# A post-norm decoder layer with product-key experts: expert units cut into halves of four rows, key search spread over the MLP, and biases added by DMA

## The chip, the cores and the metric

The kernel runs on one core of a Trainium2 chip. TensorE (PE) multiplies matrices, VectorE (DVE), ScalarE (ACT) and GpSimd (POOL) work element by element, SyncE (SP) and POOL start DMAs. The metric is the device time of one execution of the whole program, in microseconds; lower is better. All data is float32.

## The reference, cut to what matters

Input `x` is 8 x 512 x 512 (batch, tokens, features), the context 8 x 120 x 512. Each batch is independent:

```python
x = layernorm(x + self_attention(x))           # 16 heads of 32, rotary, causal, bias bo
x = layernorm(x + cross_attention(ctx, x))     # the queries are x, keys and values the 120 context rows
x = layernorm(x + ffn(x))

def ffn(x):
    q   = (x @ Wq.T) as 2 sides x 4 heads x 64
    sim = q . keys                              # 128 keys for each side and head
    top 8 of each side, 64 sums of pairs, top 8 of those: 8 experts per head, 32 per token
    w   = silu(x . down_embed[expert]) * softmax(score)
    mlp = (silu(x @ Wg.T) * (x @ Wu.T)) @ Wd.T  # inner width 2048
    return mlp + sum of w * up_embed[expert]
```

## The kernel before

A batch has 4 tiles of 128 tokens (`TT`), features are 4 blocks of 128 (`CC`). Every engine has one instruction stream, written out by hand and looped over the 8 batches; semaphores join the streams. A batch runs through: the first projections and rotary parts ("start"), 16 self-attention units (4 head groups x 4 tiles), the output projection with its norms ("out"), 4 cross-attention units, the second output projection with its norms and the expert queries ("last"), and the MLP.

**MLP.** 16 chunks of 128 inner features. `gate_up` (L603) is 8 matmuls of 512 columns, `down` (L613) 4; the profile counts each as two. PE runs `gate_up(k)`, then `down(k-1)`. ACT takes `silu` of the gate (L895), DVE's `hidden` (L1178, L1182) multiplies it by the other side; `down(k)` waits for `hidden(k)`. Two buffers alternate, so PE can be about one chunk ahead. The last `down` of a batch stands in the start of the next one. The weights pass through a ring of six 512 KB pieces that SP loads.

**Experts.** `route` (L1027) is the key search of one tile on DVE: top-8 searches and the index list `idx`. `gather` (L1305, its DMA at L1315) on POOL fetches one row of 4 KB for each of 128 tokens, a down and an up half side by side, into one of 16 slots of `rowsG`. The 128 gathers of a batch are 16 units of 8 (4 heads x 4 tiles). A "wide" unit is worked so: `product` (L1072) multiplies four down halves by `x2` in one DVE instruction, ACT sums them one by one (`expert_sums`, L733) and takes their `silu`, `weigh` (L1093) multiplies by the softmax weight, and `add_row` (L1106) adds one weighted up half to `y3`; each second add frees two slots through `rows_used`, for which the gathers wait in order. A "narrow" unit uses `dot` (L1083), one DVE instruction for a row, and an `Exp` on ACT.

**The plan.** The expert work is a list of steps, cut up by tables (L74 to L82). Units 0 to 8 are stepped through in the MLP, beside chunks 4 to 15 by `MLP_STEPS`; chunks 0 to 3 hold the four key searches. The 119 steps left are "deferred": the next batch does them at 39 places in its start, attention and last part (`START`, `BESIDE_SELF`, ...). A wide unit q has 11 steps (`wide_step`, L1124): both halves of the product of unit q+1, the weigh of q, eight adds of q. After the last batch the up halves left over are added by PE (L716 on).

**Biases.** POOL adds the output biases `bo` and `bo2` to the residual `xres` in four instructions each (L1331, L1337), ahead of the deferred gathers in its own stream.

**Rotary.** `rope_parts` (L937) leaves a sine part in SBUF, SP sends it through two DMAs that swap neighbouring partitions (`swap`, L285), and `rope_sum` (L949) adds it once it has landed. In the start, SP's first two swaps stand behind the load of ring piece 5, which waits for the last `down` (L316 to L325).

## Time and profile before

| | us |
|---|---|
| median of 3 runs (lowest, highest) | 3942.07 (3933.58, 3950.62) |
| the profiled execution, its own time | 3943.4 |
| its span, first to last instruction | 3941.7 |
| mean granted TensorE clock | 0.891 |

Every batch repeats the same pattern, so one batch in the middle is read stage by stage. The span excludes only 1.7 us around the program. A "wait" row tells which engine and line sat idle, and whose result ended the idle time; the same idle time can be seen from several engines. A window's row gives the stretch (us from the span's start), its length, the busy us and instruction count of PE, PEld, DVE, ACT and POOL in turn, the granted TensorE clock, the busy share of the 16 DMA engines and GB/s.

### The profile page before, as it was taken

Reading aid. Unit: us, or ns where it says so; the run is one execution under the profiler, and the core shown is the slowest. Engines: PE = TensorE matmul, PEld = TensorE weight load, DVE = VectorE, ACT = ScalarE, POOL = GpSimd, SP = SyncE. Lnnn points to the kernel's source line nnn. Section 1 sums busy time; section 2 is a strip of 40 time slices with the busy share of each in tenths; the row PEclk is TensorE's granted clock in tenths of the full one; section 3 lists DMA queues with packets and bytes.
Section 4 is the critical chain, followed back from the end, with each engine's and each line's share of the span. In section 5 each row is a group of like instructions: output and inputs, shape, how many; then the busy total and the mean of one; then the engine's idle time right before and its main releaser. Section 6 shows DMA issues by size and latency. Waiting matters only on the chain.

```text
span 3941.7 us, 47809 instructions
## 1 busy us (share of the span) xinstructions
PE 3108.7 (79%) x14384; PEld 1621.7 (41%) x14384; DVE 2573.2 (65%) x5477; ACT 1438.4 (36%) x4520; POOL 1185.9 (30%) x1125
## 2 busy tenths in 40 slices
PE   8897778967889679876789768896788967889654
PEld 4552345423553235532355324552345423553221
DVE  3475667846687567865678557784667856687543
ACT  4522254322642225432352324522254322642221
POOL 1014422244123442234321333214422234123332
PEclk9998898978989889998899889898899978999777
DMA  3136744567346773366554665446753567346653
GB/s 121 51 143 247 271 164 136 201 235 282 118 144 240 259 251 130 135 249 245 212 166 166 219 253 201 148 155 240 264 177 133 201 233 281 123 144 240 218 203 139
DMA packets 214264, 762.39 MB, mean 193 GB/s; under 512 B 25424, under 2 KB 26832, under 8 KB 211920
## 3 DMA queue, kind: packets, MB, share of 16 engines
q0 software_dynamic: 150016, 545.33, 39.1%
q1 hardware_dynamic: 63952, 213.55, 15.2%
q8 instruction: 132, 2.16, 0.2%
q14 instruction: 164, 1.34, 0.1%
HBM read 733.61 MB, written 8.39 MB: 188 GB/s over the span
## 4 chain that ended last, share of the span: by engine, by line
DVE 32%; PE 25%; DMA 16%; issue 14%; ACT 6%; POOL 6%; SPq 1%; DVEq 0%; POOLq 0%; ACTq 0%
DMA rowsG<-table_dram,idx 13%; DVE y L1117 13%; POOL rowsG L1315 6%; PE S L405 5%; PE T L495 4%; PE M L397 4%; DVE rowsG L1081 4%; ACT vp L797 3%; DMA swapped<-sined 3%; DVE top1i L1036 2%; PE S L451 2%; PE T L397 2%; ACT vp L788 2%; DVE top L1034 1%; PE S L471 1%
## 5 line engine op out<-in xcount | busy, mean ns | idle before, releaser
L1315 POOL DMA_INDIRECT rowsG<-table_dram,idx x1024 | 1071.8, 1047 | 2143.9 <-DVE y L1117 1502.7
L620 PE MATMUL S<-ring,qT 128*128 128x512 f32 x1024 | 603.2, 744 | 451.9 <-DVE qT L1182 451.9
L1081 DVE TENSOR_TENSOR rowsG<-rowsG,x 128x2048 f32<-128x2048 f32 x172 | 392.8, 2291 | 744.6 <-DMA rowsG<-table_dram,idx 744.4
L740 ACT ACTIVATE rowsG<-rowsG 128x512 f32<-128x512 f32 x688 | 423.8, 617 | 1010.0 <-DVE rowsG L1081 1009.4
L1117 DVE SCALAR_TENSOR_TENSOR y<-rowsG,gall,y 128x512 f32<-128x512 f32 x944 | 744.7, 789 | 27.0
L620 PEld LDWEIGHTS S<-ring,qT 128*128 128x128 f32 x1024 | 240.5, 243 | 803.6 <-DVE qT L1182 451.5
L609 PE MATMUL T<-actT,ring 128*128 128x512 f32 x1024 | 450.7, 593 | 0.0
L495 PE MATMUL T<-identf,vp 128*128 128x128 f32 (+1 forms) x1792 | 294.0, 305 | 164.7 <-ACT vp L788 93.2
L731 ACT ACTIVATE pT<-T 128x512 f32<-128x512 f32 (+3 forms) x512 | 264.9, 558 | 213.4 <-PE T L495 213.1
L495 PEld LDWEIGHTS T<-identf,vp 128*128 128x128 f32 (+1 forms) x1792 | 222.7, 155 | 243.3 <-issue 203.2
L788 ACT ACTIVATE vp<-S,nmax 128x256 f32<-128x256 f32 (+3 forms) x512 | 262.9, 535 | 111.6 <-DVE nmax L959 111.5
L959 DVE TENSOR_REDUCE nmax<-S 128x2 f32<-128x1024 f32 (+3 forms) x256 | 199.1, 819 | 154.5 <-PE S L454 154.5
L609 PEld LDWEIGHTS T<-actT,ring 128*128 128x128 f32 x1024 | 194.0, 190 | 243.1 <-issue 242.2
L1089 DVE CUSTOM_DVE_ANT_0 rowsG<-rowsG,x 128x512 f32<-128x512 f32 x336 | 218.0, 690 | 22.4 <-issue 20.8
L609 PE MATMUL M<-actT,ring 128*128 128x512 f32 x512 | 230.2, 592 | 0.0
L609 PE MATMUL O<-actT,ring 128*128 128x512 f32 x512 | 230.2, 592 | 0.0
L797 ACT ACTIVATE vp<-S,nmax 128x120 f32<-128x120 f32 x512 | 175.8, 411 | 15.2 <-DVE nmax L965 15.2
L405 PE MATMUL S<-ring,xT 128*128 128x512 f32 x384 | 180.2, 624 | 0.0
L397 PE MATMUL M<-xT,ring 128*128 128x512 f32 x320 | 156.2, 611 | 4.3 <-issue 4.3
L397 PE MATMUL T<-actT,ring 128*128 128x128 f32 (+1 forms) x768 | 124.9, 316 | 34.2 <-ACT actT L731 27.9
L609 PEld LDWEIGHTS O<-actT,ring 128*128 128x128 f32 x512 | 97.3, 190 | 123.2 <-issue 123.2
L609 PEld LDWEIGHTS M<-actT,ring 128*128 128x128 f32 x512 | 97.3, 190 | 122.5 <-issue 122.5
(152 smaller groups left out, 3741.6 us busy)
## 6 DMA issues: line engine op xcount, KB each, us to landing
ring<-pieces_dram SPq DMA_DIRECT2D x336, 512.0 KB, 5.0
swapped<-sined SPq DMA_DIRECT2D x128, 128.0 KB, 3.1
rowsG<-table_dram,idx POOLq DMA_INDIRECT x1024, 6.4
xT<-x_feat_dram SPq DMA_DIRECT2D x8, 1024.0 KB, 6.6
xres<-x_tok_dram SPq DMA_DIRECT2D x8, 1024.0 KB, 8.7
out_dram<-y POOLq DMA_DIRECT2D x32, 256.0 KB, 3.6
ctxT<-ctx_feat_dram SPq DMA_DIRECT2D x8, 240.0 KB, 8.6
bo_all<-rows_dram SPq DMA_DIRECT2D x2, 256.0 KB, 5.6
```

The lines of the kernel that those rows point to most:

```text
L397: last = mm(dst[:, columns], lhsT=w[:, c, (j % 2) * P:(j % 2 + 1) * P], rhs=rhs[:, c, columns], start=(c == 0), stop=(c == CC - 1))
L405: last = mm(dst.rearrange("p (s f) -> p s f", s=2), lhsT=lhs[:, c, columns], rhs=w[:, c], start=(c == 0), stop=(c == CC - 1))
L495: last = nc.tensor.transpose(T[0:size, bank, dst:dst + P], prob[:, hh, k * size:(k + 1) * size], identf[:, :])
L609: last = mm(gu_banks[k % 2][side], lhsT=w[:, c, (k % 2) * P:(k % 2 + 1) * P], rhs=actT[:, c, :], start=(c == 0), stop=(c == CC - 1))
L620: last = mm(accs[t], lhsT=hid[k % 2][:, t * P:(t + 1) * P], rhs=w, start=(k == 0), stop=(k == CHUNKS - 1))
L731: return nc.scalar.activation(dst, src, ACT.Identity, bias=bias, scale=scale)
L740: last = nc.scalar.activation(row, row, ACT.Identity, accum_out=dots[:, t, h * TOPK + e:h * TOPK + e + 1])
L788: last = nc.scalar.activation(prob[:, hh, 0:width], S[:, hh, 0:width], ACT.Exp, bias=nmax[:, u % 2, hh:hh + 1], accum_out=rsum[:, g % 2, t ...
L797: last = nc.scalar.activation(prob[:, hh, t * LKV:(t + 1) * LKV], S[:, hh, t * LKV:(t + 1) * LKV], ACT.Exp, bias=nmax[:, u % 2, hh * TT + ...
L1081: v.tensor_tensor(rows_, rows_, bc(x2[:, t, :], 1, [P, TOPK // 2, D]), ALU.mult).then_inc(prod_ready, 1)
L1117: ins = v.scalar_tensor_tensor(out=y3[:, t, :], in0=rowsG[:, g % SLOTS, D:EROW], scalar=gall[:, t, column:column + 1], in1=base, op0=ALU.m ...
L1315: g.indirect_dma_start(out=rowsG[:, n % SLOTS, :], out_offset=None, in_=table, in_offset=bass.IndirectOffsetOnAxis(ap=idx[:, t, e:e + 1], ...
```

## The change

Four edits. The wide unit is worked in halves of four rows: 12 steps in place of 11, each half being the product of the following half, four adds, and the weigh of the following half (`weigh_half`); ACT takes `silu` for four rows at a time. The key searches of tiles 0 to 3 stand in chunks 0, 1, 5 and 9, expert steps run from chunk 2 on, and softmax weights are made for two tiles at a time, in chunks 2 and 10. The tables of deferred steps are rewritten (120 steps: start 28 to 24, self-attention 26 to 39, out 10 to 8, cross-attention 38 to 30, last 17 to 19), and `rope_sum` calls go to later places on DVE. The biases are added by two DMAs that accumulate into `xres`, 1 MB each, issued by POOL; DVE waits for the whole of each. Units 0 to 8 are still the ones done in the MLP. The core of the diff:

```diff
-WIDE_STEPS = TOPK + 3
+HALF = TOPK // 2
+WIDE_STEPS = 2 * (HALF + 2)
 NARROW_STEPS = 2 * TOPK + 2
 NOW_UNITS = 9
 WIDE = NOW_UNITS + 1
 NOW_STEPS = NOW_UNITS * WIDE_STEPS
 NOW = NOW_UNITS * TOPK
 ALL_STEPS = WIDE * WIDE_STEPS + (EUNITS - WIDE) * NARROW_STEPS
-MLP_STEPS = [4, 8] + [9] * 8 + [8, 7]
-assert len(MLP_STEPS) == CHUNKS - TT and sum(MLP_STEPS) == NOW_STEPS
-
-START = (4, 3, 0, 7, 7, 5, 2)
-BESIDE_SELF = (2, 1, 2, 1, 2, 1, 2, 1, 2, 1, 2, 1, 3, 2, 2, 1)
-BESIDE_OUT = (2, 3, 2, 3)
-BESIDE_CROSS = (8, 0, 5, 5, 5, 5, 5, 5)
-BESIDE_LAST = (3, 3, 3, 8)
+SILUS = 2 * WIDE + EUNITS - WIDE
+ROUTES = (0, 1, 5, 9)
+WEIGHTS_AT = (2, 10)
+MLP_STEPS = [0, 0, 6, 10, 10, 0, 10, 10, 10, 0, 10, 10, 10, 10, 8, 4]
+assert len(MLP_STEPS) == CHUNKS and sum(MLP_STEPS) == NOW_STEPS
+
+START = (4, 3, 2, 5, 5, 4, 1)
+BESIDE_SELF = (3, 2, 2, 2) * 3 + (4, 3, 3, 2)
+BESIDE_OUT = (2, 2, 2, 2)
+BESIDE_CROSS = (6, 0, 4, 4, 4, 4, 4, 4)
+BESIDE_LAST = (3, 3, 3, 10)
...
     q, s = unit_of(n)
-    done = s - 3 if q < WIDE else s - TOPK - 2
-    return q * TOPK + max(0, done) // 2 * 2
+    if q < WIDE:
+        half, s = divmod(s, HALF + 2)
+        return q * TOPK + half * HALF + min(HALF, max(0, s - 1)) // 2 * 2
+    return q * TOPK + max(0, s - TOPK - 2) // 2 * 2
...
                     q, s = unit_of(n)
-                    if q + 1 < WIDE and s < 2:
-                        expert_sums(b, q + 1, s)
-                        if s == 1:
-                            expert_silu(b, q + 1)
+                    if q < WIDE and s % (HALF + 2) == 0:
+                        following = 2 * q + s // (HALF + 2) + 1
+                        if following < 2 * WIDE:
+                            expert_sums(b, following // 2, following % 2)
+                            expert_silu(b, following // 2, following % 2)
...
-                    if k == TT - 1:
-                        act.wait_ge(shifted_ready, at(b, TT, TT))
-                        nc.scalar.activation(expo[:, :, :, :], expo[:, :, :, :], ACT.Exp).then_inc(expo_ready, 1)
-                    if k == TT:
+                    for pair in range(2):
+                        if k == ROUTES[2 * pair + 1]:
+                            act.wait_ge(shifted_ready, at(b, TT, 2 * pair + 2))
+                            two = expo[:, 2 * pair:2 * pair + 2, :, :]
+                            nc.scalar.activation(two, two, ACT.Exp).then_inc(expo_ready, 1)
+                    if k == WEIGHTS_AT[0]:
                         expert_sums(b, 0, 0)
-                        expert_sums(b, 0, 1)
-                        expert_silu(b, 0)
-                    if k >= TT:
-                        beside_expert(b, mlp_steps(k))
+                        expert_silu(b, 0, 0)
+                    beside_expert(b, mlp_steps(k))
...
-                    dve.wait_ge(xb_ready if n < TT else xb2_ready, at(b, TT, t + 1))
+                    dve.wait_ge(xb_ready if n < TT else xb2_ready, at(b, 16, 16))
...
+            def route_weights(b, pair):
+
+                tiles = slice(2 * pair, 2 * pair + 2)
+                dve.wait_ge(expo_ready, at(b, 2, pair + 1))
...
+                rows_ = rowsG[:, first:first + HALF, 0:D]
+                v.tensor_tensor(rows_, rows_, bc(x2[:, t, :], 1, [P, HALF, D]), ALU.mult).then_inc(prod_ready, 1)
...
+            def weigh_half(b, q, half):
+
+                t, h = divmod(q, EH)
+                part = slice(h * TOPK + half * HALF, h * TOPK + (half + 1) * HALF)
+                dve.wait_ge(silu_ready, at(b, SILUS, 2 * q + half + 1))
+                link(v.tensor_tensor(gall[:, t, part], act_out[:, t, part], soft[:, t, part], ALU.mult))
...
             def wide_step(b, q, s):
-                if s < 2 and q + 1 < WIDE:
-                    product(b, q + 1, s)
-                elif s < 2:
-                    dot(b, q + 1, s)
-                elif s == 2:
-                    weigh(b, q, True)
+                half, s = divmod(s, HALF + 2)
+                following = 2 * q + half + 1
+                if s == 0 and following < 2 * WIDE:
+                    product(b, following // 2, following % 2)
+                elif s == 0:
+                    dot(b, WIDE, 0)
+                elif s <= HALF:
+                    add_row(b, q, half * HALF + s - 1)
+                elif following < 2 * WIDE:
+                    weigh_half(b, following // 2, following % 2)
                 else:
-                    add_row(b, q, s - 3)
+                    dot(b, WIDE, 1)
...
                 rope_parts(b, 1)
-                rope_sum(b, 0)
                 beside(2)
                 if not first:
                     add_mlp(b - 1, rows_left(deferred_steps(3)[0]))
+                rope_sum(b, 0)
                 rope_sum(b, 1)
                 for place in range(3, 6):
                     beside(place)
                 rope_parts(b, 2)
                 beside(6)
-                rope_sum(b, 2)
...
                         divide(b, g - 1)
-                        if g < CC - 1:
-                            rope_sum(b, 2 * g + 2)
                     if i == 1 and g < CC - 1:
                         rope_parts(b, 2 * g + 3)
-                    if i == 2 and g < CC - 1:
+                        rope_sum(b, 2 * g + 2)
+                    if i == 3 and g < CC - 1:
...
-                    if k < TT:
-                        route(b, k)
-                    if k == TT:
+                    if k in ROUTES:
+                        route(b, ROUTES.index(k))
+                    if k == WEIGHTS_AT[0]:
                         product(b, 0, 0)
-                        product(b, 0, 1)
-                        route_weights(b)
-                    if k >= TT:
-                        for n in mlp_steps(k):
-                            expert_step(b, n)
+                    if k in WEIGHTS_AT:
+                        route_weights(b, WEIGHTS_AT.index(k))
+                    if k == WEIGHTS_AT[0]:
+                        weigh_half(b, 0, 0)
+                    for n in mlp_steps(k):
+                        expert_step(b, n)
                     hidden(b, k)
...
+            for h in range(2 * NOW_UNITS + 1, 2 * NOW_UNITS + 4):
+                product(NB - 1, h // 2, h % 2)
...
+            def add_bias(bias, done):
+
+                pool.sem_inc(pool_gate, 1)
+                pool.dma_start(xres[:, :, :], bias[:, :].unsqueeze(1).to_broadcast([P, TT, D]),
+                               accum_op=ALU.add).then_inc(done, 16)
...
                 pool.wait_ge(x_in, at(b, 16, 16))
-                for t in range(TT):
-                    g.tensor_tensor(xres[:, t, :], xres[:, t, :], bo_all[:, :], ALU.add).then_inc(xb_ready, 1)
+                add_bias(bo_all, xb_ready)
                 if not first:
                     for place in range(FIRST_OUT + 2):
                         deferred(b, place)
-                for t in range(TT):
-                    pool.wait_ge(xt_done, at(b, 2 * TT, t + 1))
-                    g.tensor_tensor(xres[:, t, :], xres[:, t, :], bo2_all[:, :], ALU.add).then_inc(xb2_ready, 1)
+                pool.wait_ge(xt_done, at(b, 2 * TT, TT))
+                add_bias(bo2_all, xb2_ready)
```

## Rows read from the trace of the kernel before

**Rows 1.** The page: busy time of PE and PEld; the chain by engine

```profile
PE 3108.7 (79%) x14384; PEld 1621.7 (41%) x14384; DVE 2573.2 (65%) x5477; ACT 1438.4 (36%) x4520; POOL 1185.9 (30%) x1125
...
DVE 32%; PE 25%; DMA 16%; issue 14%; ACT 6%; POOL 6%; SPq 1%; DVEq 0%; POOLq 0%; ACTq 0%
```

**Rows 2.** Windows by stage: MLP, start, self, out, cross, last

```profile
1651.70:1891.30 239.60, 180.47 (x378) 77.10 (x377) 149.36 (x302) 67.26 (x192) 87.78 (x86) 0.88 0.67 242
1891.30:1933.50 42.20, 30.90 (x81) 13.15 (x79) 31.00 (x55) 3.66 (x6) 25.23 (x23) 0.93 0.84 293
1933.50:2017.10 83.60, 75.07 (x753) 46.74 (x754) 55.32 (x104) 59.88 (x186) 9.98 (x10) 0.95 0.34 117
2017.10:2044.10 27.00, 24.84 (x134) 15.57 (x133) 21.13 (x59) 3.65 (x6) 9.06 (x8) 1.00 0.51 162
2044.10:2085.00 40.90, 28.67 (x223) 19.04 (x224) 37.21 (x78) 32.53 (x150) 12.90 (x12) 0.83 0.58 203
2085.00:2125.30 40.30, 37.96 (x223) 26.38 (x221) 32.02 (x101) 9.16 (x15) 1.64 (x3) 0.96 0.17 58
```

**Rows 3.** Waits, whole span: us in total, times, longest us

```profile
POOL rowsG L1315 <- DVE y L1117: 1502.7, 161, 39.7
...
DVE rowsG L1081 <- DMA rowsG<-table_dram,idx: 744.4, 140, 15.0
PE S L620 <- DVE qT L1182: 451.9, 71, 11.9
```

**Rows 4.** Timeline of PE in the MLP: start, us, instruction, [idle before]

```profile
1668.98 7.03 PE L609 MATMUL T<-actT,ring 128*128 128x512 f32 x16
...
1679.28 3.60 PE L609 MATMUL O<-actT,ring 128*128 128x512 f32 x8
...
1754.99 6.44 PE L620 MATMUL S<-ring,qT 128*128 128x512 f32 x8 [10.12 <-DVE qT L1182]
```

**Rows 5.** Timeline of DVE in the MLP: hidden, product, weigh, adds

```profile
1660.92 0.69 DVE L1182 TENSOR_TENSOR qT<-qT,T 128x512 f32<-128x512 f32 x1
...
1672.28 0.69 DVE L1182 TENSOR_TENSOR qT<-qT,M 128x512 f32<-128x512 f32 x1
...
1790.38 2.29 DVE L1081 TENSOR_TENSOR rowsG<-rowsG,x 128x2048 f32<-128x2048 f32 x1 [2.69 <-DMA rowsG<-table_dram,idx]
1792.58 0.16 DVE L1103 TENSOR_TENSOR gall<-act_out,soft 128x8 f32<-128x8 f32 x1
...
1808.17 2.29 DVE L1081 TENSOR_TENSOR rowsG<-rowsG,x 128x2048 f32<-128x2048 f32 x1 [8.36 <-DMA rowsG<-table_dram,idx]
...
1818.79 6.29 DVE L1117 SCALAR_TENSOR_TENSOR y<-rowsG,gall,y 128x512 f32<-128x512 f32 x8
```

**Rows 6.** Gathers: a unit's last issue on POOL; min/median/max of issue (ns); landing

```profile
1805.37 0.99 POOL L1315 DMA_INDIRECT rowsG<-table_dram,idx  x1 [0.30 <-issue]
...
L1315 POOL DMA_INDIRECT rowsG<-table_dram,idx x1024: 984/990/1531, 247.6 to 3907.4; - x171
...
DMA to landing us min/median/max: 4.2/6.4/13.4
```

**Rows 7.** Windows of 10 us in the MLP, columns as in rows 2

```profile
1670.00:1680.00 10.00, 10.00 (x25) 4.40 (x24) 9.38 (x42) 0.60 (x1) 7.70 (x8) 1.00 1.02 409
...
1760.00:1770.00 10.00, 8.29 (x19) 3.36 (x17) 2.40 (x2) 2.56 (x8) 2.66 (x3) 0.97 0.95 348
```

**Rows 8.** Timelines of DVE and POOL in the start

```profile
1897.62 7.03 DVE L1117 SCALAR_TENSOR_TENSOR y<-rowsG,gall,y 128x512 f32<-128x512 f32 x3
...
1932.88 0.69 DVE L953 TENSOR_TENSOR qT<-qT,swapped 128x512 f32<-128x512 f32 x1 [4.14 <-DMA swapped<-sined]
...
1897.58 4.93 POOL L1331 TENSOR_TENSOR xres<-xres,bo_all 128x512 f32<-128x512 f32 x4
```

**Rows 9.** The page, DMA issues: out<-in, count, size, median us to landing

```profile
swapped<-sined SPq DMA_DIRECT2D x128, 128.0 KB, 3.1
...
xres<-x_tok_dram SPq DMA_DIRECT2D x8, 1024.0 KB, 8.7
```

More of the change, by code:

```diff
@@ L96, in mlp_steps @@
 def mlp_steps(k):
-    first = sum(MLP_STEPS[:k - TT])
-    return range(first, first + MLP_STEPS[k - TT])
+    first = sum(MLP_STEPS[:k])
+    return range(first, first + MLP_STEPS[k])
 def unit_of(n):
@@ L737, in expert_sums @@
                 act.wait_ge(prod_ready, at(b, 2 * WIDE, 2 * q + half + 1))
-                for e in range(half * TOPK // 2, (half + 1) * TOPK // 2):
+                for e in range(half * HALF, (half + 1) * HALF):
                     row = rowsG[:, (q * TOPK + e) % SLOTS, 0:D]
@@ L742, in expert_sums, with expert_silu @@
                 last.then_inc(sums_ready, 1)
-            def expert_silu(b, q):
+            def expert_silu(b, q, half):
                 t, h = divmod(q, EH)
-                part = slice(h * TOPK, (h + 1) * TOPK)
-                act.wait_ge(sums_ready, at(b, 2 * WIDE, 2 * q + 2))
+                part = slice(h * TOPK + half * HALF, h * TOPK + (half + 1) * HALF)
+                act.wait_ge(sums_ready, at(b, 2 * WIDE, 2 * q + half + 1))
                 nc.scalar.activation(act_out[:, t, part], dots[:, t, part], ACT.Silu).then_inc(silu_ready, 1)
@@ L909, in _ @@
                 batch(b, False)
-            for q in range(WIDE, EUNITS):
-                expert_sums(NB - 1, q, 0)
-                expert_sums(NB - 1, q, 1)
-                expert_silu(NB - 1, q)
+            for h in range(2 * NOW_UNITS + 1, 2 * EUNITS):
+                expert_sums(NB - 1, h // 2, h % 2)
+                expert_silu(NB - 1, h // 2, h % 2)
         @block.vector
@@ L1142, in narrow_step @@
                 elif s == TOPK + 1:
-                    weigh(b, q, False)
+                    weigh(b, q)
                 elif s > TOPK + 1:
@@ L1277, in _ @@
                 batch(b, False)
-            for half in range(2):
-                product(NB - 1, WIDE, half)
+            for h in range(2 * NOW_UNITS + 1, 2 * NOW_UNITS + 4):
+                product(NB - 1, h // 2, h % 2)
             add_mlp(NB - 1, NOW)
@@ L1285, in _ @@
                         product(NB - 1, q + 1, half)
-                weigh(NB - 1, q, True)
+                for half in range(2):
+                    if q > NOW_UNITS or half > 0:
+                        weigh_half(NB - 1, q, half)
                 if q >= NOW_UNITS + 2:
```

35 lines of the change are left out of this document (15 added, 20 removed).

## The prediction

> **What bounds the kernel now.** I read the page's busy shares and its chain first, then the stages of one batch, then the waits, and last the timelines of the stage that stood out. PE is the busiest engine, yet DVE holds more of the chain, and DMA and "issue" hold 30% between them [rows 1]: no engine is full, so the time is lost in hand-overs. Batch 3 from one MLP start to the next takes 473.6 us, cut into MLP, start, self-attention, out, cross-attention and last part [rows 2]. The MLP is half of it: 239.6 us, in which PE, DVE and DMA are busy 180.5, 149.4 and 0.67 of the time. Nobody is full there either. The waits say how they hold each other [rows 3]: PE waits for `hidden` (L1182), DVE's `product` waits for gathered rows, POOL's gathers wait for DVE's `add_row`. That is a ring. The longest idle of DVE, 8.36 us, stands before a product, just after the eighth gather of its unit was issued [rows 5, 6]: sixteen slots hold two units of eight rows, so the rows of unit q+1 can only be fetched once unit q-1 is added, and unit q is not added until q+1 has been multiplied. Fetch and arithmetic take turns, some 22 us per unit.
>
> **MLP stage, PE.** A chunk is a `gate_up` pair and a `down`. Unhindered, the pair starting at 1668.98 and its `down` lead to the next pair at 1679.28: 10.30 us [rows 4], 3.43 us per eight matmuls. Sixteen pairs and fifteen `down`s are 15 x 10.30 + 6.87 = 161.4 us against 239.6. The 78.2 us between are 451.9 / 8 = 56.5 us of waits [rows 3] and 21.7 us of slow restarts: a `down` behind a 10.12 us wait takes 6.44 us, where eight matmuls take 3.60 [rows 4]. With PE kept busy both go.
>
> **MLP stage, DVE.** A key search with its `hidden` is 11.36 us (1660.92 to 1672.28), `hidden` alone 0.60, a product 2.20, a weigh 0.16, eight adds 6.29 [rows 5]. The stage holds 4 x 11.36 + 12 x 0.60 + 19 x 2.20 + 72 x 0.786 + 19 x 0.16 = 154.0 us, and about 1 us for the weights in two parts. It fits under PE, barely. The plan gives ten steps to a usual chunk, 1.67 halves of 2.20 + 3.14 + 0.16, with `hidden` 9.8 us against PE's 10.30; a search chunk is 1.06 us too long. In the first chunks the search of tile 0 still comes first, so the gathers start no earlier; the search of tiles 2 and 3 now stands in chunks 5 and 9, where sixteen slots are already full.
>
> **Does the half unit break the ring?** Four halves fit the slots. Between the last add of half h and the product of half h+4 lie two products, two rounds of adds and weighs, 11.0 us, and about 0.7 of `hidden`. The last two gathers take 2 x 1.29 us to issue, then land: 2.6 + 6.4 = 9.0 us at the median, 16.0 at the longest 13.4 [rows 6]. At the median nothing waits. Each `weigh_half` adds a wait of DVE for ACT; behind it stand the next product and `hidden`, so PE. Four sums and a silu on ACT run beside the four adds; ACT is busy 67.3 of 239.6 us [rows 2], and I take up to 0.2 us for each of 18. Two more table swaps for the second `Exp` stand in a search chunk, where ACT has nothing else; nil, or 3 us if that cover fails.
>
> **MLP stage, DMA.** This is the term that decides. The stage moved 242 GB/s x 239.6 us = 58 MB in 0.67 x 239.6 = 160.5 us of full engines [rows 2], 361 GB/s when full. Before the last product 76 gathers (39.8 MB, each 128 rows of 4 KB by the code), 18 weight pieces (9.4, each 512 KB) and the stores and inputs (3.2) must land: 52.4 MB, 145 us, and gathering can begin only some 10 us in. That ends at 155, when PE is at chunk 15. So DMA goes from two thirds to nearly full. In ten-step chunks the demand is 6.67 rows and 1.5 pieces in 10.30 us, 415 GB/s; stretches show 409 when only gathers flow and 348 at a share of 0.95 beside weights [rows 7]. It runs behind there and catches up in chunks 5 and 9, where instead it idles up to 6 us each if it is not behind. I take 6 us, ends 0 and 18 (ten-step chunks stretched to 4.28 MB / 361 = 11.9 us).
>
> The Trainium skill (DMA: Bandwidth & Descriptors, "Where 436 GB/s comes from") says that between HBM and SBUF about 358 GB/s binds for each core. The trace disagrees for 10 us stretches (409) and agrees as a mean; by the rule the 52.4 MB take 146 us, by the best row 128.
>
> Stage: 161.4 + 3 (search chunks, ACT) + 1.6 (two more adds in the last place before the first search, 2 x 0.786) + 6 = 172 us. Saved 67.6 x 8 batches = **541 us**, ends 50 x 8 and 75 x 8.
>
> **Start.** Seven batches carry deferred steps here. Three adds took 7.03 us where three of 0.786 are 2.4: POOL's four bias additions ran just then, 4.93 us [rows 8]. They become one DMA. `rope_sum` of tiles 0 and 2 goes later; one such wait, 4.14 us, stood right before the first scores [rows 8], though the swaps stay behind a weight load on SP that waits for the last `down`, so the first two sums may still wait 2 to 3 us each. Four steps fewer are about 3 us. PE needs eight projections, 27.5 us, then rope parts, an add: 29.5 against 42.2. But DMA is at 0.84 there, 35.4 us of full engines [rows 2], so I take 34: 8 x 7 = **57 us**, ends 0 and 12.7.
>
> **Bias by DMA.** No row shows an accumulating DMA. 1 MB landed in 8.7 us when loaded, 128 KB in 3.1 between SBUF places [rows 9]. Lower end 3 us (1 MB at 361 GB/s), upper 26 (three such loads). I take 8.7, the same bytes. The results are needed a stage or more later (self-attention 83.6 us, cross 40.9 [rows 2]), so the wait itself is hidden. Behind it on POOL's queue are the gathers; the rows in hand cover some 10 us, so only the part of the upper end beyond that would cost, 16 us each. POOL's wait for four transposes instead of one each holds nothing new: the fourth was awaited before the same gathers.
>
> **The rest.** Self-attention gets 13 more steps, 9.8 us, under 28.3 us of idle DVE [rows 2]: +1.5, ends 0 and 9.8. Out and cross lose 10 steps, 7.5 us; cross has 3.7 us of idle DVE, so some is real: -3, ends 0 and -7.5. Together -1.5 x 7 = **-10 us**. The tail behind the last batch keeps its loop; its first products change place, 0, within 5.
>
> **Sum.** 541 + 57 + 10 = 608. The profiled execution took 3943.4 us (span 3941.7), 1.3 above the median of the three; 3943.4 - 608 = 3335.
>
> **Rivals.**
> Landings under a full DMA. If rows take 13.4 us, the longest now, each pair of halves stretches by 16.0 - 11.7 = 4.3 us, 18 halves by 39; the stage is then 205 and start gains half: 3943 - 8 x 35 - 28 = about 3635. For it speaks the 0.67 that becomes nearly 1, against it the median of 6.4 though these stretches are already at 0.95 and above while gathers flow.
> POOL starved. If an issue always took 1.53 us, the longest of 1024 [rows 6], a ten-step chunk needs 6.67 x 1.83 = 12.2 us, 1.9 more over 10.8 chunks, 20 us: 3943 - 8 x 52 - 57 = about 3470. The median of 0.99 beside adds speaks against it. The Trainium skill (SBUF — State Buffer, "Who interferes with whom") has DVE lock GpSimd out for whole instructions, which is this mechanism, though it names other instructions than those here.
> Slower. The accumulating DMA sits in front of the gathers, DVE reaches product or dot without rows, and everything behind it on DVE, `hidden` and maxima, then PE, stands still. To eat 608 us and end 0.5% above it would have to cost 78 us a batch, 39 per transfer past the cover of 10: about 49 us for 1 MB, twice my upper end. At that point, 3963 and more; at the upper end of 26 us, 3335 + 15 x 16 = about 3575.
> No change. The half units do not help because rows arrive only as fast as now. Against it: DMA is at 0.67 and POOL busy 87.8 of 239.6 in that stage.
>
> **Chances.** Forecast with its ends, 3260 to 3450: 0.75. Late landings 0.11, starved POOL 0.05, accumulation partly exposed 0.04, no change 0.02, slower 0.03. The range 3260 to 3520 holds the first and the starved POOL, 0.80; 3260 is MLP at 165 with start at 31. A measurement of this kernel can tell about 0.5%, 20 us, from none: faster 0.95, same 0.02, slower 0.03.
>
> **What would show it.** Right: MLP stage near 172 us with DMA share above 0.85, PE's wait for L1182 down from 451.9 to under 100 us in total, no add longer than 1 us in the start, start near 34. Wrong: products still idle 5 us or more for rows (late landings), POOL's issues at 1.5 us (starved), idle DVE before residual norms, or a hole in POOL behind the bias DMA (slower).

## The result, and the profile after

The changed kernel took 3387.8 us (median; 3385.38 to 3388.81) against 3938.8 us (3933.58 to 3950.62) for the kernel before, timed beside it: ratio 0.8597, 95% interval 0.8575 to 0.8618. It is faster by 551 us. The forecast of 3335 us was 53 us too low, inside its range; the profiled execution took 3385.4 us, so 558 of the predicted 608 us came.

The page of the changed kernel: busy time of the engines, the chain by engine, the gathers' group (busy us and mean ns, then idle time and its releaser), and the accumulating DMA with its median landing.

```profile
PE 2976.3 (88%) x14384; PEld 1571.2 (46%) x14384; DVE 2531.0 (75%) x5587; ACT 1481.8 (44%) x4630; POOL 1341.1 (40%) x1077
...
PE 32%; DVE 28%; issue 14%; DMA 12%; ACT 8%; POOL 4%; SPq 0%; DVEq 0%; POOLq 0%; ACTq 0%
...
L1332 POOL DMA_INDIRECT rowsG<-table_dram,idx x1024 | 1286.1, 1256 | 1343.7 <-DVE y L1129 736.4
...
xres<-bo_all POOLq DMA_DIRECT2D x16, 1024.0 KB, 10.9
```

PE, at 79% in [rows 1], is now at 88% and leads the chain. POOL has lost its 64 bias additions and is nevertheless busier, 1341 us against 1186: keep that in mind.

The stages of batch 3, cut at the same instructions and with the same columns as [rows 2]: MLP, start, self-attention, out, cross-attention, last.

```profile
1439.30:1617.40 178.10, 165.98 (x378) 71.96 (x377) 147.91 (x317) 69.68 (x196) 116.60 (x90) 0.98 0.86 330
1617.40:1650.10 32.70, 30.89 (x81) 13.15 (x79) 23.83 (x49) 6.42 (x15) 11.10 (x10) 1.00 0.97 332
1650.10:1733.60 83.50, 74.72 (x753) 46.17 (x754) 64.92 (x122) 59.65 (x186) 23.13 (x22) 0.98 0.48 162
1733.60:1760.50 26.90, 24.74 (x134) 15.55 (x133) 18.11 (x60) 3.65 (x6) 3.39 (x3) 1.00 0.63 216
1760.50:1801.80 41.30, 29.89 (x220) 19.99 (x221) 32.41 (x65) 32.57 (x149) 8.77 (x8) 0.78 0.50 146
1801.80:1842.10 40.30, 37.96 (x226) 26.74 (x224) 32.55 (x100) 9.29 (x15) 1.20 (x2) 0.97 0.17 54
```

The period went from 473.6 to 402.8 us. The MLP gave 61.5 us (239.6 to 178.1) and the start 9.5 (42.2 to 32.7); nothing else moved by more than 0.4. Times 8 and 7 that is 492 + 66 = 558 us, the difference of the profiled executions. Batch 3 stands for the others only roughly: over all batches of the two traces the MLPs, with the end behind the last one, give 478 us, the seven starts 62 and everything else 19.

The waits of the ring, whole span, against [rows 3]:

```profile
POOL rowsG L1332 <- DVE y L1129: 736.4, 131, 23.1
...
DVE rowsG L1088 <- DMA rowsG<-table_dram,idx: 221.2, 77, 15.2
...
PE S L626 <- DVE qT L1198: 89.3, 56, 6.1
```

All three have shrunk by half or more: PE's wait for `hidden` from 451.9 to 89.3 us. Of the products' 221 us, 85 stand behind the last batch, outside the stage (88 of 744 before). In the MLPs a batch's products waited 82 us for rows and now wait 17, and the 65 us between are what the stage lost, and a little more. POOL's and DVE's timelines in the MLP show one reason for what is left, which the prediction had put aside (start, us, instruction, idle before).

```profile
1555.89 0.99 POOL L1332 DMA_INDIRECT rowsG<-table_dram,idx  x1 [10.38 <-DVE y L1129]
1557.18 2.69 POOL L1332 DMA_INDIRECT rowsG<-table_dram,idx  x1 [0.30 <-issue]
...
1563.20 2.85 POOL L1332 DMA_INDIRECT rowsG<-table_dram,idx  x1 [0.30 <-issue]
...
1569.38 2.10 POOL L1332 DMA_INDIRECT rowsG<-table_dram,idx  x1 [0.31 <-issue]
...
1594.29 0.99 POOL L1332 DMA_INDIRECT rowsG<-table_dram,idx  x1 [0.30 <-issue]
```

```profile
1556.72 2.29 DVE L1088 TENSOR_TENSOR rowsG<-rowsG,x 128x2048 f32<-128x2048 f32 x1
...
1562.90 2.29 DVE L1088 TENSOR_TENSOR rowsG<-rowsG,x 128x2048 f32<-128x2048 f32 x1
...
1568.32 2.29 DVE L1088 TENSOR_TENSOR rowsG<-rowsG,x 128x2048 f32<-128x2048 f32 x1
...
1594.58 2.29 DVE L1088 TENSOR_TENSOR rowsG<-rowsG,x 128x2048 f32<-128x2048 f32 x1 [5.77 <-DMA rowsG<-table_dram,idx]
```

An issue of 0.99 us takes 2.69, 2.85 or 2.10 us when it begins while a product runs. The three begin 0.46, 0.30 and 1.06 us into their products, and all end 0.86 or 0.87 us after the product's end (1557.18 + 2.69 against 1556.72 + 2.29, and so on). Over the whole trace 158 of the 1024 issues begin inside a product: 148 of them end 0.86 or 0.87 us after it, and the other ten, which begin in its first 0.03 us, take 0.99. An issue that is already running when a product begins is not held by it: the one at 1594.29 runs 0.70 us beside the product of 1594.58 and takes its 0.99. In the kernel before no issue began inside a product. All issues together take 1286 us where they took 1071.8 before, a mean of 1256 ns against 1047. With the 0.30 us between two, 6.67 rows of a ten-step chunk are 6.67 x 1.556 = 10.4 us of POOL, as long as PE's chunk of 10.30 [rows 4]. POOL has nothing to spare there, and a product late in the stage waits, as the last one above does for 5.77 us.

### The profile page after: what moved, and what is told of

It reads as the page before. It is cut to its first block, busy times and chain, and to the rows that moved or that the text cites. A ratio compares the mean times of both kernels' runs of the same rounds, so it can differ in the third digit from the quotient of the medians.

```text
span 3383.7 us, 48121 instructions
## 1 busy us (share of the span) xinstructions
PE 2976.3 (88%) x14384; PEld 1571.2 (46%) x14384; DVE 2531.0 (75%) x5587; ACT 1481.8 (44%) x4630; POOL 1341.1 (40%) x1077
## 4 chain that ended last, share of the span: by engine, by line
PE 32%; DVE 28%; issue 14%; DMA 12%; ACT 8%; POOL 4%; SPq 0%; DVEq 0%; POOLq 0%; ACTq 0%
DMA rowsG<-table_dram,idx 10%; DVE y L1129 9%; PE S L411 5%; PE T L501 5%; ACT vp L804 5%; POOL rowsG L1332 4%; PE M L403 4%; DVE rowsG L1088 4%; PE T L403 3%; PE S L457 3%; ACT vp L795 2%; DVE top1i L1042 2%; DMA swapped<-sined 2%; PE O L516 2%; PE S L626 2%
## 5 line engine op out<-in xcount | busy, mean ns | idle before, releaser
L1332 POOL DMA_INDIRECT rowsG<-table_dram,idx x1024 | 1286.1, 1256 | 1343.7 <-DVE y L1129 736.4
L1129 DVE SCALAR_TENSOR_TENSOR y<-rowsG,gall,y 128x512 f32<-128x512 f32 x944 | 708.6, 751 | 22.5
L1088 DVE TENSOR_TENSOR rowsG<-rowsG,x 128x2048 f32<-128x2048 f32 x172 | 394.8, 2296 | 259.4 <-DMA rowsG<-table_dram,idx 221.2
L626 PE MATMUL S<-ring,qT 128*128 128x512 f32 x1024 | 481.9, 615 | 89.4 <-DVE qT L1198 89.3
L626 PEld LDWEIGHTS S<-ring,qT 128*128 128x128 f32 x1024 | 195.9, 196 | 364.1 <-issue 239.8
L1339 POOL DMA_DIRECT2D out_dram<-y x32 | 18.5, 579 | 419.0 <-DVE y L1014 415.9
L804 ACT ACTIVATE vp<-S,nmax 128x120 f32<-128x120 f32 x512 | 176.0, 405 | 15.2 <-DVE nmax L971 15.2
## 6 DMA issues: line engine op xcount, KB each, us to landing
xres<-bo_all POOLq DMA_DIRECT2D x16, 1024.0 KB, 10.9
```

The source lines that it names most:

```text
L626: last = mm(accs[t], lhsT=hid[k % 2][:, t * P:(t + 1) * P], rhs=w, start=(k == 0), stop=(k == CHUNKS - 1))
L804: last = nc.scalar.activation(prob[:, hh, t * LKV:(t + 1) * LKV], S[:, hh, t * LKV:(t + 1) * LKV], ACT.Exp, bias=nmax[:, u % 2, hh * TT + ...
L1088: v.tensor_tensor(rows_, rows_, bc(x2[:, t, :], 1, [P, HALF, D]), ALU.mult).then_inc(prod_ready, 1)
L1129: ins = v.scalar_tensor_tensor(out=y3[:, t, :], in0=rowsG[:, g % SLOTS, D:EROW], scalar=gall[:, t, column:column + 1], in1=base, op0=ALU.m ...
L1332: g.indirect_dma_start(out=rowsG[:, n % SLOTS, :], out_offset=None, in_=table, in_offset=bass.IndirectOffsetOnAxis(ap=idx[:, t, e:e + 1], ...
```

## The experiments

All are edits of the changed kernel unless something else is said. Three questions: what the halves are worth, what still holds the MLP, and which of the smaller edits pay.

**The ring: landing of a whole unit.** The first product of a unit waits for its eight rows.

```diff
-                for slot in range(first, first + HALF):
+                for slot in range(first, first + (HALF if half else TOPK)):
```

> The changed kernel, but the product of a unit's first four rows also waits for the landing of its last four, as a unit of eight did. Everything else stays. Theory (the gain of the MLP is that a half needs only its own four rows): the last pair of the unit before is released only some 6 us of VectorE work before, issue and landing take 9 to 10 us, so 2 to 5 us of wait return at eight or nine units: MLP 195 to 220 us, total 3520 to 3700 us. Rival (the gain is in the order of the steps and the spread searches, not in the landing): MLP stays near 178 us, total 3385 to 3420 us.

Measured: 3676.72 us (two runs; ratio 0.9317, 0.9286 to 0.9348). The MLP of batch 3, and three of DVE's products in it:

```profile
1540.25:1754.71 214.46, 175.27 (x379) 75.05 (x377) 147.82 (x317) 69.54 (x196) 107.08 (x91) 0.92 0.76 281
```

```profile
1584.11 2.29 DVE L1088 TENSOR_TENSOR rowsG<-rowsG,x 128x2048 f32<-128x2048 f32 x1 [1.66 <-DMA rowsG<-table_dram,idx]
...
1589.55 2.29 DVE L1088 TENSOR_TENSOR rowsG<-rowsG,x 128x2048 f32<-128x2048 f32 x1
...
1600.48 2.29 DVE L1088 TENSOR_TENSOR rowsG<-rowsG,x 128x2048 f32<-128x2048 f32 x1 [4.79 <-DMA rowsG<-table_dram,idx]
```

Every other product waits again: the first half of a unit for rows that it doesn't use. The MLP grows by 36.4 us, times 8 that is 291 us against the 289 lost, and the granted clock of the stage falls from 0.98 to 0.92. These 289 us are not a part of the 551, though: in the kernel before, too, each product waited only for its own four rows (`product`, L1072), and the expectation's "as a unit of eight did" is wrong. What differs between the three kernels is the work that DVE does between the last release of a half's slots and that half's product. By the order of their steps it was four adds (3.1 us) for a unit's first half and one product (2.2 us) for its second before the change; it is two products with two rounds of adds (11.0 us) after it, and one of each (5.5 us) for every other product in this run. Issue and landing took 9.0 us in the prediction's count, and the MLP takes 239.6, 178.1 and 214.5 us in that order. The halves open the ring by this order of products and adds. The order was not tried in the kernel before by itself.

**The spread searches.** All four searches first, as before, with the halves kept.

```diff
-ROUTES = (0, 1, 5, 9)
-WEIGHTS_AT = (2, 10)
-MLP_STEPS = [0, 0, 6, 10, 10, 0, 10, 10, 10, 0, 10, 10, 10, 10, 8, 4]
+ROUTES = (0, 1, 2, 3)
+WEIGHTS_AT = (4, 5)
+MLP_STEPS = [0, 0, 0, 0, 6, 10, 10, 10, 10, 10, 10, 10, 10, 10, 8, 4]
```

> The key searches of all four tiles stand in chunks 0 to 3 again, the softmax weights in chunks 4 and 5, and the 108 steps of halves beside chunks 4 to 15 (6, nine times 10, 8, 4). If the halves are what pays: the stage is 183 to 195 us (nine ten-step chunks in a row with issues of 11 us each, and no search chunk in which POOL catches up) and the time 3430 to 3520. If the spreading pays by itself: the stage is back above 220 us and the time above 3700.

Measured: 3392.67 us, ratio 0.8601 (0.8581 to 0.862), nearly the interval of the changed kernel. The MLP is 177.3 us and DVE waits 228.2 us for rows, against 178.1 and 221.2. My expectation of a loss fell: the pauses in chunks 5 and 9 give POOL and DMA time to catch up, and the same work without pauses, started two chunks later, ends at the same time. The MLP is also 176.8 us with the biases on POOL and 177.4 with the old order of the rotation sums (two runs below). That leaves the halves, with their order of steps, for the gain of the stage.

**What still holds the MLP: issue or bytes.** One run shortens DVE's instruction, the other halves the bytes (2 KB for a token in place of 4; other rows are read, and the expert outputs, the up halves, are left out).

```diff
-                rows_ = rowsG[:, first:first + HALF, 0:D]
-                v.tensor_tensor(rows_, rows_, bc(x2[:, t, :], 1, [P, HALF, D]), ALU.mult).then_inc(prod_ready, 1)
+                for slot in range(first, first + HALF):
+                    row = rowsG[:, slot, 0:D]
+                    last = v.tensor_tensor(row, row, x2[:, t, :], ALU.mult)
+                last.then_inc(prod_ready, 1)
```

> The product of a half (one DVE instruction over four rows, 2.29 us) is issued as four instructions of one row each; nothing else changes. Issue theory: in the ten-step chunks the MLP is paced by POOL's gather issues, and one that falls beside a product takes 1.9 to 2.9 us where one alone takes 0.99; with short instructions the mean issue falls from 1256 ns to 1100 or less, PE's wait for hidden from 89 us to 50 or less, and the time is 3340 to 3370. Transfer theory: the pace is set by the DMA engines, 0.86 busy over the stage; then issues may get shorter but rows land no earlier, each half costs DVE some 0.24 us more, and the time is 3385 to 3420.

```diff
-                g.indirect_dma_start(out=rowsG[:, n % SLOTS, :], out_offset=None, in_=table,
+                g.indirect_dma_start(out=rowsG[:, n % SLOTS, 0:D], out_offset=None,
+                                     in_=table.rearrange("e (s d) -> (e s) d", s=2),
```

> Each gather fetches 2 KB for a token instead of 4 (the table seen as 16384 rows of 512, so other rows are fetched, and the up halves stay zero: the experts' part of the output is left out). Same number of issues, half the gathered bytes. Transfer theory: the MLP stage falls from 178.1 us to 168 or less, the products' wait for rows from 221 us to under 80, and the time is 3300 or less. Issue theory: POOL's issues keep their 1.2 us mean, rows land some 2 us earlier, the stage keeps 173 us or more and the time is 3340 to 3380.

Measured: four short products 3355.83 us (3348.46 to 3359.36; ratio 0.8507, 0.849 to 0.8523), half the bytes 3330.26 us (two runs; ratio 0.844). PE's wait for `hidden` is 58.9 us with short products, not the 50 or less of their theory. Half the bytes fell between the ranges of its two theories: products still wait 177 us for rows, and the total is faster than the one allowed and slower than the other. Two versions after these were meant to tell more: two products of two rows, and both easings at once (four one-row products and half the bytes; the up halves left out again).

```diff
-                rows_ = rowsG[:, first:first + HALF, 0:D]
-                v.tensor_tensor(rows_, rows_, bc(x2[:, t, :], 1, [P, HALF, D]), ALU.mult).then_inc(prod_ready, 1)
+                for slot in range(first, first + HALF, 2):
+                    rows_ = rowsG[:, slot:slot + 2, 0:D]
+                    last = v.tensor_tensor(rows_, rows_, bc(x2[:, t, :], 1, [P, 2, D]), ALU.mult)
+                last.then_inc(prod_ready, 1)
```

> The product of a half as two instructions of two rows, 1.15 us each. If a gather's issue on GpSimd is held as long as the VectorE instruction that it meets: longest issue 1.6 to 2.0 us (3.1 with one of 2.29 us, 1.52 with four of 0.6 us), total between 3356 and 3375 us. Rival (the time between the instructions doesn't matter, the sum of them does): longest near 3 us and total 3380 to 3390 us. Second rival (any cut does as well): total as with four, 3350 to 3360 us.

> Both limits eased at once: the product of a half as four one-row instructions, and 2 KB per token in place of 4 (other rows are read, the expert outputs that the adds need are left out and stay zero). Alone they gave 174.0 and 172.3 us of MLP against 178.1. Theory (issue beside a product, and the bytes, are two delays of the same landing): together 167 to 171 us of MLP, total 3290 to 3325 us. Rival (both ease the same thing, what is left is VectorE's and TensorE's own work): no better than the better one, 172 to 174 us, total 3325 to 3345 us.

Measured: two products 3357.92 us (ratio 0.8513, 0.8497 to 0.8529), both easings 3254.6 us (ratio 0.8254, 0.8236 to 0.8273). The issues on POOL (min/median/max in ns), first of the changed kernel, then with two products, with four, and with half the bytes:

```profile
L1332 POOL DMA_INDIRECT rowsG<-table_dram,idx x1024: 984/992/3095, 242.8 to 3348.3; - x171
```

```profile
L1334 POOL DMA_INDIRECT rowsG<-table_dram,idx x1024: 984/992/2030, 242.1 to 3320.7; - x171
```

```profile
L1334 POOL DMA_INDIRECT rowsG<-table_dram,idx x1024: 984/992/1519, 241.2 to 3311.6; - x171
```

```profile
L1332 POOL DMA_INDIRECT rowsG<-table_dram,idx x1024: 993/1008/3122, 242.3 to 3293.9; - x171
...
DMA to landing us min/median/max: 3.3/4.6/11.5
```

The longest issue follows the length of the DVE instruction: 3.1 us beside 2.29, 2.0 beside two shorter ones, 1.5 beside four; half the bytes leave it at 3.1. And the MLP of batch 3 with four products, with half the bytes, with both:

```profile
1422.50:1596.50 174.00, 165.49 (x378) 71.13 (x376) 151.88 (x374) 69.81 (x196) 99.87 (x91) 0.99 0.85 340
```

```profile
1420.45:1592.72 172.27, 164.48 (x378) 71.72 (x377) 147.74 (x317) 69.70 (x196) 120.55 (x87) 0.99 0.66 210
```

```profile
1396.50:1562.16 165.66, 163.25 (x378) 70.73 (x377) 152.03 (x374) 69.82 (x196) 100.73 (x90) 1.00 0.70 225
```

The first takes 4.1 us off the stage though it adds 4 us to DVE, the second 5.8, both together 12.4: two delays of the same landing. The two theories of these runs are therefore both right in part. With both gone, PE is busy for 163.3 of 165.7 us and 4 us stand between the stage and the 161.4 that PE needs. The total of that run is below what either theory gave it, 101 us less than with four products. Of the 97 us between the two profiled executions the MLPs, with the end behind the last one, give 81 over all batches, the starts 15. Cutting the product in two or in four gives the same total, though the mean issue differs (1177 and 1100 ns), and why the second cut adds nothing was not followed; both beat the changed kernel by about 1%.

**Biases.** First without the two accumulating DMAs (the biases are left out of the sum), then with POOL's four instructions each in their place.

```diff
-                pool.dma_start(xres[:, :, :], bias[:, :].unsqueeze(1).to_broadcast([P, TT, D]),
-                               accum_op=ALU.add).then_inc(done, 16)
+                pool.sem_inc(done, 16)
```

> The two accumulating DMAs are left out (POOL raises their semaphores at once), so the biases bo and bo2 are not added. Forecast's step: they are hidden, the time stays within 0.5%, 3371 to 3405. Rival: 1 MB that lands in 10.9 us ahead of the gathers and beside the swaps delays the start by 2 to 4 us a batch, and without it the time is 3355 to 3370.

```diff
-                add_bias(bo_all, xb_ready)
+                for t in range(TT):
+                    g.tensor_tensor(xres[:, t, :], xres[:, t, :], bo_all[:, :], ALU.add).then_inc(xb_ready, 1)
...
```

> The changed kernel with the biases added by GpSimd instructions again, four per bias, each tile released by itself. Theory (the shorter start comes from fewer expert steps there, the accumulating transfer gives little): start 33 to 36 us per batch against 32.7, total 3390 to 3415 us. Rival (the start became shorter because the bias adds left GpSimd): start back to 38 or more, total above 3430 us.

Measured: without them 3378.09 us (3371.56 to 3392.03; ratio 0.8566, 0.8538 to 0.8593), with POOL's instructions 3386.31 us (ratio 0.8582, 0.8564 to 0.86), just under its theory's 3390. The start of that last kernel, and POOL and DVE in it:

```profile
1619.63:1652.60 32.97, 30.77 (x81) 13.07 (x79) 26.19 (x48) 6.43 (x15) 17.12 (x13) 1.00 0.81 287
```

```profile
1622.04 7.43 POOL L1354 TENSOR_TENSOR xres<-xres,bo_all 128x512 f32<-128x512 f32 x4 [1.60 <-issue]
1626.59 4.22 DVE L1129 SCALAR_TENSOR_TENSOR y<-rowsG,gall,y 128x512 f32<-128x512 f32 x3
...
1639.23 0.69 DVE L959 TENSOR_TENSOR qT<-qT,swapped 128x512 f32<-128x512 f32 x1 [0.23 <-DVE y L1190]
```

The collision of [rows 8] is back, four bias additions of 7.43 us beside three adds of 4.22 in place of 2.3, and it costs next to nothing: the start is 33.0 us against 32.7. The delay falls into a wait that is there anyway: the first rotation sum (the last line) finds its swapped half landed, where it waits 3.17 us for it in the changed kernel (shown below).

**Order of the rotation sums.** The sums stand where they stood before the change.

```diff
                 rope_parts(b, 1)
+                rope_sum(b, 0)
                 beside(2)
                 if not first:
                     add_mlp(b - 1, rows_left(deferred_steps(3)[0]))
-                rope_sum(b, 0)
                 rope_sum(b, 1)
...
                 beside(6)
+                rope_sum(b, 2)
...
                         divide(b, g - 1)
+                        if g < CC - 1:
+                            rope_sum(b, 2 * g + 2)
                     if i == 1 and g < CC - 1:
                         rope_parts(b, 2 * g + 3)
-                        rope_sum(b, 2 * g + 2)
-                    if i == 3 and g < CC - 1:
+                    if i == 2 and g < CC - 1:
```

> The changed kernel with the sums of the rotations where they stood before: two ahead of the third start place, one at its end, the others one unit earlier. Theory (the order is worth only the few waits for the swapped halves, 3.17 and 1.42 us in the start of the changed kernel): start 32 to 35 us, self 83 to 85 us, total 3380 to 3415 us. Rival (the order is a main part of the shorter start): start above 37 us, total above 3425 us.

Measured: 3493.65 us, ratio 0.886 (0.8841 to 0.888), 106 us slower than the changed kernel. The theory fell. Start and self-attention of batch 3, and the steps of DVE and one of PE that explain them:

```profile
1665.76:1707.07 41.31, 34.19 (x80) 14.26 (x80) 24.48 (x49) 6.53 (x15) 12.94 (x13) 0.92 0.83 277
1707.07:1795.40 88.33, 76.80 (x753) 47.51 (x754) 64.38 (x121) 59.82 (x186) 20.20 (x20) 0.94 0.44 149
```

```profile
1685.33 0.69 DVE L959 TENSOR_TENSOR qT<-qT,swapped 128x512 f32<-128x512 f32 x1 [8.05 <-DMA swapped<-sined]
...
1688.25 10.15 PE L411 MATMUL S<-ring,xT 128*128 128x512 f32 x16 [5.06 <-DVE y L1190]
...
1706.46 0.69 DVE L959 TENSOR_TENSOR qT<-qT,swapped 128x512 f32<-128x512 f32 x1 [2.64 <-DMA swapped<-sined]
1707.07 2.35 DVE L965 TENSOR_REDUCE nmax<-S 128x2 f32<-128x1024 f32 x2
```

The same sum in the changed kernel, behind two adds and `add_mlp` (L1190) instead of ahead of them, and PE's projections, which follow without a wait:

```profile
1633.00 0.68 DVE L1190 TENSOR_TENSOR y<-x,S 128x512 f32<-128x512 f32 x1
1636.86 0.69 DVE L959 TENSOR_TENSOR qT<-qT,swapped 128x512 f32<-128x512 f32 x1 [3.17 <-DMA swapped<-sined]
...
1634.58 7.03 PE L411 MATMUL S<-ring,xT 128*128 128x512 f32 x16
```

And in the kernel before, in the old place:

```profile
1906.65 0.69 DVE L953 TENSOR_TENSOR qT<-qT,swapped 128x512 f32<-128x512 f32 x1 [0.81 <-DMA swapped<-sined]
```

The old order puts an 8.05 us wait in front of `add_mlp`, which needn't wait. PE's next projections wait 5.06 us for `add_mlp` and then take 10.15 us, where the same sixteen matmuls take 7.03 in the changed kernel. Another wait of 2.64 us stands in front of the first row maximum of the self-attention, on which ACT and then PE hang. The start is 8.6 us longer and the self-attention 4.8: seven batches lose 94 us of the 106. In the kernel before the same sum waited 0.81 us, behind adds of 7.03 us [rows 8], and PE waited for `add_mlp` 1.1 us in the whole run, against 37.7 here. So the 8.6 us are what the old order costs beside the rest of the change, not a share of the 9.5 us that the start gained.

Then the order alone, in the kernel before (the same lines moved the other way):

> The kernel before with nothing but the new order of the rotation sums. Undone in the changed kernel it cost 105 us, and VectorE's waits for the swapped halves were 143.5 us there against 46.3 with it. Theory (the order pays for the fuller queue of steps beside it: 12 more in the self attention and projections that end sooner; alone it can take away no more than the waits of the kernel before, 78.2 us in all): 15 to 45 us faster, 3900 to 3930 us. Rival (the order is worth some 100 us by itself, whatever stands beside it): 3830 to 3855 us. Second rival (it is worth nothing without the rest): 3935 to 3950 us.

Measured: 3899.5 us (3888.58 to 3908.63) against 3948.54, ratio 0.9875 (0.9854 to 0.9896), 49 us faster, a little above the theory's 45. Its start and self-attention:

```profile
1871.84:1909.91 38.07, 30.87 (x81) 13.15 (x79) 29.70 (x54) 3.66 (x6) 22.68 (x21) 1.00 0.84 291
1909.91:1993.40 83.49, 75.20 (x753) 46.89 (x754) 55.87 (x105) 59.86 (x186) 13.32 (x13) 0.96 0.39 134
```

The start loses 4.1 us, the 4.14 us wait of [rows 8], and the self-attention nothing; seven times 4.1 are 29 us, of the 49 between the medians or the 35 between the profiled executions (3908.63 and 3943.4); the rest was not located. So the order is worth about twice as much in the changed kernel, where `add_mlp` and PE would stand behind the first sum's wait.

**Why fewer steps beside the cross-attention gave nothing.** All 30 steps of the cross-attention moved to the self-attention.

```diff
-BESIDE_SELF = (3, 2, 2, 2) * 3 + (4, 3, 3, 2)
+BESIDE_SELF = (5, 4, 4, 4) * 3 + (5, 4, 4, 5)
-BESIDE_CROSS = (6, 0, 4, 4, 4, 4, 4, 4)
+BESIDE_CROSS = (0, 0, 0, 0, 0, 0, 0, 0)
```

> The changed kernel with all 30 expert steps beside the cross attention moved beside the self attention. Theory (the cross attention isn't bound by VectorE, which is why fewer steps there gave nothing): cross stays 40 to 41.5 us though some 24 us of VectorE's work leave it, and self grows from 83.5 to 88 to 100 us: total 3420 to 3520 us. Rival (the steps left there do delay it): cross falls by 3 us or more, to 38 us or less.

Measured: 3441.36 us (two runs; ratio 0.8721). Self-attention and cross-attention:

```profile
1671.90:1763.42 91.52, 77.54 (x753) 47.33 (x754) 82.61 (x172) 60.01 (x188) 35.88 (x32) 0.94 0.62 221
...
1790.30:1832.20 41.90, 30.10 (x225) 20.71 (x226) 15.56 (x24) 32.94 (x149) 0.00 (x0) 0.80 0.19 44
```

With DVE's work halved, 15.6 us against 32.4, the cross-attention is not a bit shorter. So the steps don't hold it. The self-attention takes 30 more at 8.0 us.

**A version that uses this.** Four one-row products, and eight units instead of nine in the MLP; the cross-attention takes ten more steps, the self-attention eleven, out and last five more, the start eight fewer.

```diff
-NOW_UNITS = 9
+NOW_UNITS = 8
-MLP_STEPS = [0, 0, 6, 10, 10, 0, 10, 10, 10, 0, 10, 10, 10, 10, 8, 4]
+MLP_STEPS = [0, 0, 6, 9, 9, 0, 9, 9, 9, 0, 9, 9, 9, 9, 6, 3]
-START = (4, 3, 2, 5, 5, 4, 1)
-BESIDE_SELF = (3, 2, 2, 2) * 3 + (4, 3, 3, 2)
-BESIDE_OUT = (2, 2, 2, 2)
-BESIDE_CROSS = (6, 0, 4, 4, 4, 4, 4, 4)
-BESIDE_LAST = (3, 3, 3, 10)
+START = (1, 0, 0, 5, 5, 4, 1)
+BESIDE_SELF = (3, 3, 3, 3) * 3 + (4, 4, 3, 3)
+BESIDE_OUT = (3, 2, 3, 2)
+BESIDE_CROSS = (8, 0, 5, 5, 5, 5, 6, 6)
+BESIDE_LAST = (4, 3, 3, 12)
```

> A version meant to beat both: product as four one-row instructions, and eight units in place of nine in the MLP, so 96 steps there in place of 108 and 138 beside the attention in place of 120: ten more beside the cross attention, which emptying showed not to be bound by VectorE, eleven more beside the self attention, eight fewer in the start. Theory (MLP is held by VectorE and landings, cross has room): MLP 165 to 170 us against 174.0, self 84 to 87 us, cross 41 to 42 us, the end of the last batch some 9 us longer: 3295 to 3345 us. Rival (what leaves the MLP comes back as waits of the self or cross attention): 3350 to 3400 us.

Measured: 3315.05 us (3305.6 to 3318.62), ratio 0.8399 (0.838 to 0.8418): 73 us faster than the changed kernel and 41 faster than the four short products alone. MLP, start, self-attention, and cross-attention:

```profile
1401.90:1571.39 169.49, 164.14 (x379) 71.76 (x377) 147.31 (x381) 64.26 (x178) 94.12 (x84) 0.99 0.83 323
...
1571.39:1600.96 29.57, 29.57 (x78) 12.98 (x79) 19.77 (x36) 6.44 (x14) 8.98 (x8) 1.00 0.75 237
1600.96:1685.30 84.34, 74.73 (x757) 45.47 (x756) 71.83 (x144) 59.43 (x187) 26.59 (x26) 1.00 0.62 212
...
1712.20:1754.10 41.90, 30.03 (x225) 20.69 (x226) 37.31 (x76) 33.02 (x151) 17.23 (x16) 0.80 0.73 245
```

The steps that left the MLP and the start cost 0.8 and 0.6 us where they went. In the start PE is busy from end to end.

## Why the prediction was right, and where it was not

**The ring was read rightly.** The three waits of [rows 3] were one ring and the half unit opens it: in the MLPs products wait 17 us a batch for rows where they waited 82, and the whole-unit run, with half as much work between release and product, brings back 289 us. PE's wait of under 100 us and a DMA share above 0.85 came as written (89.3 us, 0.86), and so did the end of the slow restarts: the granted clock of the stage rose from 0.88 to 0.98. A slow `down` is left near the end of the stage, 6.36 us behind a wait of 3.79:

```profile
1600.92 6.36 PE L626 MATMUL S<-ring,qT 128*128 128x512 f32 x8 [3.79 <-DVE qT L1198]
```

**MLP, the term that was mis-sized: 172 us predicted, 178.1 measured, 49 us in all.** Above PE's 161.4 the sum put 3 + 1.6 + 6 = 10.6 us; 16.7 were there. The prediction named the DMA as "the term that decides" and took 6 us for it. Bytes are a part of it: with the issues short, halving them takes 174.0 to 165.7. The other part is the step "the last two gathers take 2 x 1.29 us to issue". That row came from a kernel in which no issue began beside a product; one that does takes up to 3.1 us. The rival "POOL starved" had the right mechanism and 0.05 of the chance: "always took 1.53 us" was wrong as a price, since an issue costs 0.99 alone and up to three times that beside a product; on the mean of 1.256 us a chunk holds 10.4 us of POOL, not 12.2. I turned it down because "the median of 0.99 beside adds speaks against it". The median is still 992 ns; the mean and the longest show the change. The Trainium skill (SBUF — State Buffer, "Who interferes with whom") says that a DVE instruction with two SBUF inputs contends with a GpSimd instruction that reads SBUF. The product has two such inputs and the issue reads `idx`, so the prediction's remark that the page names other instructions was wrong; the trace agrees with that sentence, in the 148 issues that were held until their product ended. The page further infers that `tensor_tensor` does not stall descriptor generation; no run here contradicts that, since an issue already running keeps its 0.99 us beside a product. One reading of the DMA term was wrong too: the 409 GB/s of [rows 7] is not a stretch of gathers alone, 0.92 of its 4.09 MB were loads by SP.

**Landing.** "At the median nothing waits" was too simple. The median landing rose from 6.4 to 7.1 us, and a sign that the prediction gave for late landings, products idle for 5 us or more, is there: in seven of the eight MLPs one product waits 5.5 to 8.0 us, some 155 us into the stage, where POOL is behind. The longest waits, up to 15.2 us, stand behind the last batch.

**Searches in chunks 5 and 9.** Counted as catching up at no cost, which held, and as of use, which didn't: put first, the time is the same.

**Start: 34 predicted, 32.7 measured, by reasons that hold in part.** The 4.14 us wait went as counted: the new order alone takes 4.1 us off the start of the kernel before. I also placed that wait "right before the first scores"; it stands before the first row maximum, 10 us after the first scores. I blamed "POOL's four bias additions" for the long adds. They do lengthen them, and no add takes over 1 us any more, as written, but undoing that edit costs nothing. The other 5.4 of the 9.5 us were not taken apart; that the sum came out so near is in part luck. What I missed is that a waiting instruction holds everything behind it on its engine: with the old order left in the changed kernel, the sum of tile 0 would hold `add_mlp` for 8.05 us and PE behind it, 8.6 us a start.

**Self-attention: +1.5 predicted, -0.1 measured.** Again the order of the sums: without it the 13 further steps cost 4.8 us, inside the ends of 0 and 9.8.

**Out and cross: -3 predicted, +0.3 measured.** The step that failed is "cross has 3.7 us of idle DVE, so some is real". Idle time of an engine bounds what it could give; it doesn't show that the engine is the limit. The empty cross-attention takes 41.9 us.

**Bias by DMA.** Taken at 8.7 us and hidden. It lands in 10.9 us, and leaving both out gains 10 us of 3388 with overlapping ranges: hidden, as written, and the trace shows no instruction that waits for it. Without it the starts average 32.0 us against 33.4, so a cost of about 1 us a start is not ruled out.

```profile
L1344 POOL DMA_DIRECT2D xres<-bo_all x16: 1288/1409/1492, 17.3 to 2966.0; - x16
...
DMA to landing us min/median/max: 9.8/10.9/12.7
```

**The sum.** 541, 57 and 10 us predicted, 492, 66 and about 0 measured in batch 3, 478, 62 and 19 over all batches. ("8 x 7" stands for 8.2 x 7.) The first term is nearly all of the error.

## What to carry to other kernels

Where two engines and a transfer take turns around a ring of buffers, order the work so that between the release of a buffer and the use of its next content lies as much other work as the fetch takes: here 5.5 us in place of 11.0 for every other product cost 289 us. Put an instruction that waits for a transfer behind all the work on its engine that doesn't need it; that was worth 49 us in one of the two kernels and 106 in the other, where a wait would have held PE. Before moving load out of a stage because an engine is busy in it, empty the stage of that load once and see whether it gets shorter.

## What was not expected of the hardware

The issue of an indirect DMA on POOL is stretched by a DVE instruction with two SBUF operands that is running when the issue begins; one that starts later does not stretch it. The mean of 1024 issues is 1047 ns in the kernel before, 1256 with products of 2.29 us, 1177 with two shorter products and 1100 with four, and the longest 1.53, 3.10, 2.03 and 1.52 us. Four short instructions cost DVE 2.50 us in place of 2.29 for a half and still shorten the kernel by 32 us. The issues held by a product end 0.86 or 0.87 us after it, however far into it they began, as if they were held until it ends and then took nearly their usual 0.99 us. A product's mean length, 2.30, 1.22 or 0.69 us by the number of cuts, plus 0.87 is 3.17, 2.09 and 1.56, close above the longest issues: with several short instructions an issue is held by one of them, not by their sum.
